# Half of x and the edges on another DMA queue, and eleven dummy products instead of seven, in a graph-attention and ternary-FFN kernel

## Chip, cores and metric

One core of one Trainium2 chip. The metric is the device time of one execution in microseconds, as the median of the runs shown.

## What is computed

96 nodes with 1024 features; a graph-attention block and a feed-forward block with ternary weights, each behind a layer norm and with a residual. Shortened:

```python
h = layernorm(x)                                   # x: 96 x 1024
q, k, v = h @ wq.T + bq, h @ wk.T + bk, h @ wv.T + bv
q2, k2, v2 = (heads(a @ w.T + b) for a, w, b in    # 16 heads of 64
              ((q, wiq, biq), (k, wik, bik), (v, wiv, biv)))
mask = full(-inf); mask[src, dst] = softplus(edge_type_weights)[edge_type - 1]
attn = softmax(q2 @ k2.T / 8 + mask)               # the last of equal edges counts
x = x + (attn @ v2) @ wo.T + bo
h = round(layernorm(x) / act_scale).clip(-127, 127) * act_scale
x = x + h @ (ternary_weight - 1).T + ffn_bias
```

All weights are 1024 x 1024 and arrive as 32-bit values, so eight matrices of 4 MB are read once each.

## The kernel before

**Tiling.** Features lie on the 128 partitions, in T = 8 tiles; the 96 nodes are the columns. A weight matrix is cut into 8 chunks of 512 KB, one for each tile of outputs. Chunk g (0 to 55 for the seven projections in the order wq, wiq, wk, wik, wv, wiv, wo; 56 to 63 for the ternary weights) lands in slot g mod 24 of `slots` and raises `landed[g % 24]`.

**TensorE** (line 399 on) first runs `keep_clock(WAIT_FOR_X)`: dummy products of 512 columns over a scratch tile of zeros, into a bank that nothing reads (line 403). Then come the mean of x over features (line 410, two products, four in the records), and `project(g)` for g = 0 to 47. A projection waits for its chunk, runs 16 products of 128 x 64 weights by 96 columns (32 in the records), and raises `chunk_done`. The first layer takes the centred x, not the normalised one; its results are scaled by 1 / std later. So `project(0)` needs only the chunk and `centred`. Behind `project(2)` stands the variance product (line 442). Behind projections 6, 11, 16 and 21 stand `votes` (line 457), which find for each pair of nodes the last edge. Scores, transposes and weighted values follow between later projections, and behind projection 47 the output projection and the ternary FFN.

**VectorE** adds the two halves of x when each has landed (lines 605 to 610), centres x when the mean is there (614), copies a part of the constants (628), and only then scales the first layer's results by 1 / std (633) and makes the one-hots of the edges (638, 641). **ScalarE** first issues the small constants (317), loads its table, squares the centred x (355), takes the root (357), and later adds biases while it empties the banks. **GpSimd** converts the edges (269) when they have landed, ranks them with the constants (277), and multiplies the one-hots (281).

**Queues.** All transfers but the small constants are issued by SP, in program order, at lines 235 to 248: x half 0, x half 1, chunk 0, edges, chunk 1, const, chunk 2, and then chunks. From chunk 24 on SP waits for the slot to be free (line 243). The semaphores `s_x[0]`, `s_x[1]`, `s_edges`, `s_const` and `s_small` tell of the landings.

Of the kernel before, what the change touches and what calls it, by code (L numbers as in the profile page):

```python
# [16 lines left out]
T = F // P  # L17
# [10 lines left out]
WO = 6 * T  # L28
SLOTS = 24

WAIT_FOR_X = 7
LN_EPS = 1e-5
SCALE = 1.0 / 8.0
QB = 127.0
# [43 lines left out]
def gnn_ffn(nc, x_turned, small, const, edges, w_proj, w_ternary, out):  # L78
    ctx = ExitStack()
    with ctx:  # L80
        def sb(name, shape, dt=F32):
            return ctx.enter_context(nc.sbuf_tensor(name, shape, dt))

        def sem(name):
            return ctx.enter_context(nc.semaphore(name))
# [14 lines left out]
        x_t = sb("x_t", [P, T, N])  # L100
# [31 lines left out]
        edges_sb = sb("edges_sb", [P, 3 * EC], I32)  # L132
# [20 lines left out]
        s_x = [sem("s_x0"), sem("s_x1")]  # L153
# [13 lines left out]
        s_edges = sem("s_edges")  # L167
# [64 lines left out]

        @block.sync
        def _(sp):
            for h in range(2):
                sp.dma_start(x_t[:, 4 * h:4 * h + 4, :], x_turned[:, 4 * h:4 * h + 4, :]).then_inc(s_x[h], 16)  # L236
            for g in range(PROJ + T):
                if g == 1:
                    sp.dma_start(edges_sb[:], edges).then_inc(s_edges, 16)
                if g == 2:  # L240
                    sp.dma_start(const_sb[:], const).then_inc(s_const, 16)
                if g >= SLOTS:
                    sp.wait_ge(chunk_done, g - SLOTS + 1)
                if g < PROJ:
                    sp.dma_start(slots[:, g % SLOTS, :], w_proj[g // T, g % T]).then_inc(landed[g % SLOTS], 16)
                else:
                    sp.dma_start(slots[:, g % SLOTS, :].bitcast(I32),
                                 w_ternary[g - PROJ]).then_inc(landed[g % SLOTS], 16)
            for h in range(2):
                sp.wait_ge(s_fin, 2 * h + 2)  # L250
                sp.dma_start(out[:, 4 * h:4 * h + 4, :], res[:, 4 * h:4 * h + 4, :]).then_inc(s_out, 16)
            sp.wait_ge(s_out, 32)
# [61 lines left out]

        @block.scalar
        def _(act):
            act.dma_start(small_sb[:], small).then_inc(s_small, 16)

            def evacuate(g, dst):
                if g < T:  # L320
                    act.wait_ge(scaled, g + 1)
                    nc.scalar.activation(dst, dst, ACT.Identity, bias=column(BIAS + g)).then_inc(evacuated, 1)
                    return
                act.wait_ge(chunk_done, g + 1)
                nc.scalar.activation(dst, proj_ps[:, g % 2, 0:N], ACT.Identity,  # L325
                                     bias=column(BIAS + g)).then_inc(evacuated, 1)
# [73 lines left out]
        def _(pe):  # L400
            def keep_clock(n):
                for _ in range(n):
                    nc.tensor.matmul(mid[0:N, 3, :], scratch[:, 0:N], scratch[:], start=True, stop=True)

            pe.wait_ge(scratch_ready, 1)
            keep_clock(WAIT_FOR_X)
            pe.wait_ge(pool_step, 1)
            pe.wait_ge(x_summed, 4)
            for c in range(0, P, D):
                mm = nc.tensor.matmul(turn_ps[c:c + D, 0, 0:N], all_mean[:, 0:D], x_all[:], start=True, stop=True)  # L410
            mm.then_inc(s_x_mean, 1)

            def weights_landed(g):
                pe.wait_ge(landed[g % SLOTS], 16 * (g // SLOTS + 1))
# [421 lines left out]
```

## Time and profile before

| | us |
|---|---|
| median of 3 runs | 119.82 |
| lowest, highest | 119.38, 120.47 |
| the profiled execution | 119.5 |
| its span (first to last instruction) | 117.4 |
| TensorE busy | 102.2 (87%) |
| VectorE, ScalarE, GpSimd busy | 57.9, 41.0, 20.7 |
| mean granted TensorE clock over the span | 0.996 |
| read from HBM | 34.18 MB, mean 295 GB/s over the span |

The rows further down come from the one profiled execution. A busy TensorE is not one at its peak: products overlap, and their ends are modelled. PE is TensorE, PEld its weight loads, DVE VectorE, ACT ScalarE, POOL GpSimd, SP SyncE; a q behind a name is that engine's sequencer, which waits and issues DMAs. "issue" is time in which an engine waited for nothing that the profile names.

### The profile page before, as it was taken

To read this page: it belongs to the slowest core of one execution; us is meant where nothing else is said; L and a number is where in the kernel's file an instruction comes from. 1 tells how busy PE (TensorE), PEld (TensorE's weight loads), DVE (VectorE), ACT (ScalarE), POOL (GpSimd) and SP (SyncE) were. 2 spreads that over 40 slices of the span, in tenths; PEclk is the share of its full clock that TensorE was granted. 3 is DMA by queue.
4 is the path that set the end of the run, shared out by engine and by line. 5 is a ranking of instruction groups with operands and counts; after the bars stand their busy time and mean duration, and the time that the engine had idled before them with its cause. 6 is when DMAs were issued, how large, how long until landed. Compare 5 with 4: busy or idle time off the path is not lost.

```text
span 117.4 us, 4743 instructions
## 1 busy us (share of the span) xinstructions
PE 102.2 (87%) x2119; PEld 93.4 (80%) x2119; DVE 57.9 (49%) x148; ACT 41.0 (35%) x119; POOL 20.7 (18%) x33
## 2 busy tenths in 40 slices
PE   6669999789897969697989979999999997996980
PEld 2269999789797959596978979897989897994880
DVE  0580471896504480682002970001889884716862
ACT  5030561613431513322221358662131600792330
POOL 3041036041204900000000023203434000000200
PEclk9999999999999999999999999999999999999998
DMA  3899999999999999999999999999972000000003
GB/s 98 269 331 416 419 410 406 410 403 413 405 406 412 405 406 408 409 405 410 405 410 406 409 409 403 410 408 409 412 316 89 0 6 0 6 0 6 0 6 134
DMA packets 10243, 34.88 MB, mean 297 GB/s; under 512 B 1392, under 2 KB 2032, under 8 KB 10224
## 3 DMA queue, kind: packets, MB, share of 16 engines
q1 hardware_dynamic: 10080, 34.55, 74.7%
q8 instruction: 17, 0.28, 1.0%
q10 hardware_dynamic: 144, 0.04, 0.1%
q14 instruction: 2, 0.02, 0.0%
HBM read 34.18 MB, written 0.39 MB: 295 GB/s over the span
## 4 chain that ended last, share of the span: by engine, by line
PE 73%; issue 8%; DVE 6%; ACT 5%; DMA 4%; SPq 1%; DVEq 0%
PE proj_ps L419 56%; PE mid L419 4%; DMA slots<-in_w_proj 4%; ACT w_bf L384 3%; PE mid L492 2%; PE mid L581 2%; DVE w_sum L738 2%; PE mid L475 2%; PE mid L466 1%; PE turn_ps L482 1%; PE mid L457 1%; PE mid L515 1%; ACT sq L389 1%; DVE res L792 1%; SPq L236 1%
## 5 line engine op out<-in xcount | busy, mean ns | idle before, releaser
L419 PE MATMUL proj_ps<-act_t,slots 128*64 128x96 f32 x768 | 35.0, 247 | 3.6 <-issue 3.5
L419 PEld LDWEIGHTS proj_ps<-act_t,slots 128*64 128x64 f32 x768 | 32.9, 137 | 4.8 <-issue 4.6
L419 PE MATMUL proj_ps<-xn_t,slots 128*64 128x96 f32 x512 | 24.2, 248 | 3.2 <-issue 3.1
L419 PEld LDWEIGHTS proj_ps<-xn_t,slots 128*64 128x64 f32 x512 | 22.1, 137 | 4.6 <-issue 4.1
L651 DVE COPY_PREDICATED winner<-att 96x384 f32<-96x384 uint32 x12 | 9.0, 749 | 9.1 <-ACT att L333 8.3
L325 ACT ACTIVATE qk<-proj_ps,small_sb 128x96 f32<-128x96 f32 x16 | 5.4, 340 | 18.5 <-PE proj_ps L419 18.5
L325 ACT ACTIVATE act_t<-proj_ps,small_sb 128x96 f32<-128x96 f32 x16 | 5.4, 340 | 17.4 <-PE proj_ps L419 17.4
L300 POOL TENSOR_TENSOR att<-att,rsm 96x384 f32<-96x384 f32 x4 | 3.3, 823 | 35.8 <-DVE rsm L725 35.8
L738 DVE TENSOR_REDUCE w_sum<-slots 128x8 f32<-128x1024 f32 x8 | 9.6, 1209 | 0.0
L419 PE MATMUL proj_ps<-x_centred,slots 128*64 128x96 f32 x128 | 7.7, 291 | 1.2 <-DMA slots<-in_w_proj 1.2
L281 POOL TENSOR_TENSOR src_hot<-src_is,vote_w 128x576 bf16<-128x576 bf16 x4 | 4.9, 1214 | 21.9 <-DVE src_is L641 21.9
L419 PEld LDWEIGHTS proj_ps<-x_centred,slots 128*64 128x64 f32 x128 | 7.2, 171 | 1.6 <-DMA slots<-in_w_proj 1.5
L419 PE MATMUL proj_ps<-out_t,slots 128*64 128x96 f32 x160 | 7.3, 246 | 0.0
L715 DVE SCALAR_TENSOR_TENSOR att<-mid,mask 96x384 f32<-96x384 f32 x4 | 2.2, 549 | 10.2 <-PE mid L466 10.1
L419 PEld LDWEIGHTS proj_ps<-out_t,slots 128*64 128x64 f32 x160 | 6.8, 137 | 0.0
L325 ACT ACTIVATE v_t<-proj_ps,small_sb 128x96 f32<-128x96 f32 x8 | 2.7, 340 | 10.3 <-PE proj_ps L419 10.3
L340 ACT ACTIVATE att<-att,neg_max 96x96 f32<-96x96 f32 x16 | 5.8, 362 | 0.0
L419 PE MATMUL mid<-x_centred,slots 128*64 128x96 f32 x128 | 5.6, 246 | 0.0
L419 PEld LDWEIGHTS mid<-x_centred,slots 128*64 128x64 f32 x128 | 5.4, 137 | 0.0
L307 POOL TENSOR_SCALAR w_bf<-slots 128x1024 bf16<-128x1024 int32 x4 | 4.2, 1043 | 6.6 <-DMA slots<-in_w_ternary 6.6
L389 ACT ACTIVATE sq<-y 128x96 f32<-128x96 f32 x8 | 2.2, 275 | 8.7 <-DVE y L764 8.6
L725 DVE RECIPROCAL rsm<-ssm 96x4 f32<-96x4 f32 x4 | 0.7, 171 | 9.1 <-ACT att L340 9.1
(121 smaller groups left out, 122.8 us busy)
## 6 DMA issues: line engine op xcount, KB each, us to landing
slots<-in_w_proj SPq DMA_DIRECT2D x56, 512.0 KB, 15.6
slots<-in_w_ternary SPq DMA_DIRECT2D x8, 512.0 KB, 15.9
x_t<-in_x_turned SPq DMA_DIRECT2D x2, 192.0 KB, 2.6
out<-res SPq DMA_DIRECT2D x2, 192.0 KB, 1.9
const_sb<-in_const SPq DMA_DIRECT2D x1, 160.5 KB, 5.9
edges_sb<-in_edges SPq DMA_DIRECT2D x1, 36.0 KB, 4.9
small_sb<-in_small ACTq DMA_DIRECT2D x1, 34.5 KB, 2.8
```

The lines of the kernel that those rows point to most:

```text
L281: nc.gpsimd.tensor_tensor(src_hot[:], src_is[:], vote_w[:, i * VC:(i + 1) * VC].unsqueeze(2).to_broadcast([P, VC, N]), ALU.mult).then_inc( ...
L300: nc.gpsimd.tensor_tensor(att[:, heads, :], att[:, heads, :], rsm[:, heads].unsqueeze(2).to_broadcast([N, HG, N]), ALU.mult).then_inc(s_at ...
L307: nc.gpsimd.tensor_scalar(w_bf[:, j, :], slots[:, g % SLOTS, :].bitcast(I32), -1.0, 1.0, ALU.add, ALU.mult).then_inc(wbf_pool, 1)
L325: nc.scalar.activation(dst, proj_ps[:, g % 2, 0:N], ACT.Identity, bias=column(BIAS + g)).then_inc(evacuated, 1)
L340: last = nc.scalar.activation(att[:, a, :], att[:, a, :], ACT.Exp, bias=neg_max[:, a:a + 1], accum_out=ssm[:, a:a + 1])
L384: nc.scalar.activation(w_bf[:, j, :], slots[:, g % SLOTS, :].bitcast(I32), ACT.Copy, bias=-1.0).then_inc(wbf_act, 1)
L389: nc.scalar.activation(sq[:, o, :], y[:, o, :], ACT.Square).then_inc(squares, 1)
L419: mm = nc.tensor.matmul(bank[c:c + D, :], slots[:, g % SLOTS, k * P + c:k * P + c + D], operand[:, k, :], start=(k == 0), stop=(k == T - 1))
L475: mm = nc.tensor.transpose(mid[0:N, g, i * N:(i + 1) * N], att[:, g * HG + i, :], ident[0:N, 0:N])
L492: mm = nc.tensor.matmul(mid[D * par:D * par + D, 2 * (u % 2), 0:N], v2[:, h * D:(h + 1) * D], att_t[:, a, :], start=True, stop=True)
L651: nc.vector.copy_predicated(winner[:], new.bitcast(U32), new).then_inc(votes_kept, 1)
L738: nc.vector.tensor_reduce(w_sum[:, j, :], slots[:, g % SLOTS, :].rearrange("p (k o) -> p k o", k=T), AX.X, ALU.add).then_inc(sums, 1)
```

## The change

SP issues only the first half of x, then the weights at once; the constants go in front of chunk 3 instead of chunk 2. ScalarE's queue issues the second half of x, then the small constants, then the edges. TensorE runs eight dummy products instead of seven ahead of the mean of x, and three more behind it, ahead of the first projection. Nothing else changes, and no wait is added or taken away.

```diff
--- before.py
+++ after.py
@@ -28,7 +28,8 @@
 WO = 6 * T
 SLOTS = 24
 
-WAIT_FOR_X = 7
+WAIT_FOR_X = 8
+WAIT_FOR_WEIGHTS = 3
 LN_EPS = 1e-5
 SCALE = 1.0 / 8.0
 QB = 127.0
@@ -232,12 +233,9 @@
 
         @block.sync
         def _(sp):
-            for h in range(2):
-                sp.dma_start(x_t[:, 4 * h:4 * h + 4, :], x_turned[:, 4 * h:4 * h + 4, :]).then_inc(s_x[h], 16)
+            sp.dma_start(x_t[:, 0:4, :], x_turned[:, 0:4, :]).then_inc(s_x[0], 16)
             for g in range(PROJ + T):
-                if g == 1:
-                    sp.dma_start(edges_sb[:], edges).then_inc(s_edges, 16)
-                if g == 2:
+                if g == 3:
                     sp.dma_start(const_sb[:], const).then_inc(s_const, 16)
                 if g >= SLOTS:
                     sp.wait_ge(chunk_done, g - SLOTS + 1)
@@ -314,7 +312,9 @@
 
         @block.scalar
         def _(act):
+            act.dma_start(x_t[:, 4:T, :], x_turned[:, 4:T, :]).then_inc(s_x[1], 16)
             act.dma_start(small_sb[:], small).then_inc(s_small, 16)
+            act.dma_start(edges_sb[:], edges).then_inc(s_edges, 16)
 
             def evacuate(g, dst):
                 if g < T:
@@ -409,6 +409,7 @@
             for c in range(0, P, D):
                 mm = nc.tensor.matmul(turn_ps[c:c + D, 0, 0:N], all_mean[:, 0:D], x_all[:], start=True, stop=True)
             mm.then_inc(s_x_mean, 1)
+            keep_clock(WAIT_FOR_WEIGHTS)
 
             def weights_landed(g):
                 pe.wait_ge(landed[g % SLOTS], 16 * (g // SLOTS + 1))
```

## Rows read from the trace of the kernel before

**Rows 1.** The chain that ended last, on the page: shares by engine

```profile
PE 73%; issue 8%; DVE 6%; ACT 5%; DMA 4%; SPq 1%; DVEq 0%
```

**Rows 2.** Timeline of 0 to 20 us: start, us, engine, line, operation [idle before]

```profile
0.72 0.40 ACTq L317 DMA_DIRECT2D small_sb<-in_small  x1
...
0.72 0.86 SPq L236 DMA_DIRECT2D x_t<-in_x_turned  x2
...
1.17 3.22 PE L403 MATMUL mid<-scratch 128*96 128x512 bf16 x7 [1.17 <-DVE scratch L600]
...
1.63 0.42 SPq L245 DMA_DIRECT2D slots<-in_w_proj  x1
...
3.40 0.80 DVE L605 TENSOR_TENSOR x_pair<-x_t 128x192 f32<-128x192 f32 x2 [2.27 <-DMA x_t<-in_x_turned]
...
4.62 0.26 DVE L610 TENSOR_TENSOR x_all<-x_pair 128x96 f32<-128x96 f32 x1
...
5.03 0.59 PE L410 MATMUL turn_ps<-x_all,all_mean 128*64 128x96 f32 x4 [0.63 <-DVE x_all L610]
...
8.98 0.21 DVE L628 COPY winner<-const_sb 96x96 f32<-96x96 f32 x1 [0.27 <-DMA const_sb<-in_const]
...
16.47 1.15 POOL L281 TENSOR_TENSOR src_hot<-src_is,vote_w 128x576 bf16<-128x576 bf16 x1 [7.06 <-DVE src_is L641]
```

**Rows 3.** The chain that ended last, in order of time: start us, us, what

```profile
1.63 5.16 DMA slots<-in_w_proj
...
6.83 4.70 PE proj_ps L419 x64
11.54 1.32 PE mid L419 x32
...
16.98 1.32 PE proj_ps L419 x32
...
18.70 4.11 PE proj_ps L419 x96
22.81 1.20 issue
...
36.27 5.49 PE proj_ps L419 x126
41.77 1.08 issue
...
81.17 0.09 issue
```

**Rows 4.** Windows: stretch, busy us of each engine (instructions), PEclk, DMA share, GB/s

```profile
3.25:4.50 1.25, 1.14 (x3) 0.20 (x1) 0.99 (x3) 0.00 (x0) 0.00 (x0) 1.00 0.60 146
8.50:20.00 11.50, 11.50 (x256) 11.33 (x254) 3.94 (x12) 4.02 (x10) 3.56 (x5) 1.00 1.03 414
10.50:10.75 0.25, 0.25 (x8) 0.25 (x6) 0.00 (x0) 0.00 (x0) 0.00 (x0) 1.00 0.92 377
10.75:11.00 0.25, 0.25 (x12) 0.25 (x10) 0.00 (x0) 0.00 (x0) 0.00 (x0) 1.00 1.09 442
```

**Rows 5.** Waits of TensorE: for what, us in total, times, longest

```profile
PE proj_ps L419 <- issue: 6.6, 8, 1.2
PE proj_ps L419 <- DMA slots<-in_w_proj: 1.2, 1, 1.2
```

**Rows 6.** DMA queues, 14.8 to 15.0 us: packets, MB, share of 16 engines

```profile
q8 instruction: 1, 0.02, 33.2%
```

**Rows 7.** Line 245, issue of chunk 6: ns and start, then time to landing

```profile
L245 SPq DMA_DIRECT2D slots<-in_w_proj x1: 582/582/582, 6.6 to 6.6; - x1
...
DMA to landing us min/median/max: 8.8/8.8/8.8
```

**Rows 8.** Line 245, issue of chunk 7: ns and start, then time to landing

```profile
L245 SPq DMA_DIRECT2D slots<-in_w_proj x1: 707/707/707, 7.2 to 7.2; - x1
...
DMA to landing us min/median/max: 10.6/10.6/10.6
```

## The prediction

> **What bounds the kernel now.** I read the page first. Its chain of work that ended last is 73% TensorE and 8% "issue" [rows 1]: look for what lets TensorE run and what stops it, not at the half-idle engines. The DMA engines are busy too, at 414 GB/s from 8.5 us on [rows 4]; whether TensorE waits for weights has to be read chunk by chunk.
>
> The timeline of the first 7 us [rows 2] is the part that is edited. SP issues both halves of x, then chunk 0. TensorE runs seven dummy products from 1.17 to 4.39, stands until the mean of x at 5.03 to 5.62, and stands again until 6.83, when chunk 0 has landed, at 1.63 + 5.16 = 6.79 [rows 3]. So the first wait is for weights, not for x.
>
> The chain in order of time [rows 3] then shows the pace. The first two projections (64 products) take 4.70 us; the third takes 1.32 for 32, so two should take 2.64. 2.06 us are lost. The windows [rows 4] show where that ends: the products in a quarter of a microsecond go from 8 to 12 at 10.75 us (the counts hold those still in flight; by the chain's times 1.32 / 32 is 41 ns each, which leaves 45 of the 64 for the 3.92 us before 10.75, 87 ns each). The granted-clock column reads 1.00 on both sides, so the level has to be told from the pace: half of full, 1.2 GHz, before 10.75, and 2.4 GHz after it. Before the rise TensorE had worked without a gap since 6.83; the 3.22 us of dummy products, with the pauses behind them, had not brought the rise.
>
> The third limit is less plain. The waits of TensorE list one wait for weights, the first, and eight stops of "issue" in L419, 6.6 us in all [rows 5]. In the chain they come after 126 products each (36.27 to 41.77 [rows 3]), which with their weight loads are 252 instructions. They stand inside and between projections, without regard to weights. They go with single instruction packets on the DMA queues, of which one starts at 14.8 to 15.0 us [rows 6]. TensorE's program is being fetched block by block, and from one resumption to the next it takes 36.27 to 42.85, that is 6.58 us, of which products fill 5.49. From 22.81 until the last stop at 81.17 (0.09 long) TensorE is paced by these fetches, each asked for when a block has been used up. An early gain outlives them only in so far as it makes that chain of fetches start earlier. The Trainium skill (Runtime: NRT & Kernel Launch, Instruction fetch mechanics) has blocks of 16 KiB, 256 instructions, fetched while the block before runs, at a cost that is "mostly hidden". The trace agrees on the block (252 and a few waits) and not on the cost (6.6 us of stops). By the page, nothing would hold the lead of the first products back; what that gives stands with the rivals.
>
> **The change, part by part.**
>
> *First weights behind half of x.* Chunk 0 takes the issue slot of the second half: 1.63 less 0.47 (the two x issues fill 0.72 to 1.58, 0.43 each, and a gap) is 1.16 [rows 2]. Nothing is taken from the transfers: half of x moves to ScalarE's queue and still shares the DMA engines. How much earlier do chunks land? Below: 0, if the bytes decide. Above: between 3.25 and 4.50, after x and while chunk 0 starts, the engines move 146 GB/s where they later move 414 [rows 4], which wastes 1.25 x (1 - 146/414) = 0.81 us; all of it could go. I take 0.47, the issue time, since that stretch sits just behind the issues. The Trainium skill (DMA: Bandwidth & Descriptors, Issuing engines are not separate DMA queues) says that issuing from a second engine saves only the time to issue. By it 0.47 would be the most; no row before shows a large transfer on ScalarE's queue.
>
> *x itself.* Its second half is issued 0.44 earlier, but VectorE adds the two halves one behind the other (3.40, 0.80 together [rows 2]) and starts when the first is there, which now shares the engines. x_all, done at 4.88, I take as unmoved, the mean of x at 5.03 too.
>
> *Edges and small constants on ScalarE's queue, const behind one more chunk.* ScalarE issues three DMAs (0.40 each [rows 2]) instead of one, so its table load starts 0.8 later; its first work on x waits for the centred x, which VectorE can write only behind the mean at 5.62: covered, 0. Edges come sooner. Const on SP's queue goes behind one more chunk: some 0.8 later in the stream (512 KB at 414 GB/s is 1.27, less 0.47). VectorE's copy of it, which waited for it and started at 8.98 [rows 2], stands in order ahead of the scaling of the first results; these need the third projection and the variance behind it, by the new sum near 11.0. 8.98 + 0.8 = 9.8: covered by about 1 us, and each microsecond beyond would delay the scaling by as much. The votes need GpSimd's one-hots, done at 17.62 [rows 2]; they hang on that same scaling and move up with it: 0.
>
> *Eight dummy products instead of seven, three more behind the mean.* The eighth (3.22/7 = 0.46) ends at 4.85, before 5.03: 0. The three run in TensorE's order ahead of the first projection: 5.62 + 1.38 = 7.0 at the low clock if nothing overlaps, 6.3 at the high one. I take 6.85, the middle, a little to the low side. Chunk 0 would be there at 6.79 - 0.47 = 6.32, so TensorE's own dummies decide the start, and the start itself gains nothing against 6.83. What they buy is that TensorE now has work from 1.17 on with one gap of 0.2 us, where it stood still for 1.9 of the 5.7 us before the first weights.
>
> *The sum.* With the clock up from the start, projections 0 to 5 and the variance product take 6 x 1.32 + 0.17 and end at 14.95, where projection 6 began at 16.98 [rows 3]: a lead of 2.0. Now the weights. Chunk 6 landed at 6.6 + 8.8 = 15.4 [rows 7], chunk 7 at 7.2 + 10.6 = 17.8 [rows 8], a step of 2.4 where 512 KB take 1.27. The odd 1.1 us is the instruction packet, which started at 14.9 [rows 6] and held up one DMA engine, and a chunk is there only when all engines are done. That fetch belongs to the block that ends in the third projection: back from the stop at 22.81, the start of projection 10, two times 126 products. There TensorE now is 2 us sooner, so the packet goes out near 13 and delays chunk 6 as it did chunk 7: 15.4 + 1.1 - 0.47 = 16.0. Projection 6 starts at 16.0, not 14.95, and the next block boundary lies inside it. So the fetch chain starts 16.98 - 16.0 = **0.98 us** earlier. The eight added instructions (four dummies and their weight loads) put every boundary four products earlier in the program; that cancels between asking and resuming. Behind that no product of L419 waits for weights (the one wait in [rows 5] is the first), and every later step hangs on TensorE.
>
> 119.5 (the profiled execution, 117.4 of span and 2.1 around it) less 0.98 is **118.5 us**. That execution lies 0.3 under the median of the three runs, 119.82; I don't add the 0.3, since runs of one kernel spread by 1.1 here. About 1% is what a measurement of this kernel can tell from no change: 118.6 and 121.0 are the borders.
>
> **Rivals.**
> *More than forecast.* Chunk 6 escapes the packet (the DMA engine it falls on is ahead of the others), or the whole idle stretch of 0.81 is recovered. Then projection 6 starts between 14.95 and 15.7, the lead is 1.3 to 2.0, and the time 117.5 to 118.2. If fetches held nothing back, the lead would be that of projection 7, from 18.70 to 17.8 - 0.47 = 17.3: 1.4, the same place (this is what the page on the runtime makes of it). Against it: the 1.1 us on chunk 7 in the trace. 0.20.
>
> *The clock does not rise.* The dummies have a gap in them, and seven of them had brought no rise. If the clock does not rise before 10 us, projections 0 and 1 cost 4.7 again from 6.85, and the lead is 0 to 0.3: 119.2 to 119.5. For it: the first dummies; against: before the rise at 10.75 TensorE had simply been at work since 6.83, and it now is from 1.17 on, but for that gap; and only 1.0 of the 2.06 us is needed. 0.17.
>
> *Slower: x is late behind weights.* The second half of x now shares the engines with chunk 0. If all 512 KB went ahead of it, it would land at 3.8 (the first add's 3.40 and half of 0.80) - 0.44 + 1.27 = 4.6; the sum over x would end at 5.6 in place of 4.88, the mean at 6.4, and the three dummies, which stand in order behind it, at 7.6: the first projection 0.75 late. With the clock up the weights still decide projection 6; it turns into a loss only if the clock does not rise either, 119.5 + 0.75 = 120.3. It decides from x landing after about 4.2 on. 0.08, of which half over 121.0 is generous.
>
> **How the numbers follow.** Forecast 0.55, from 0.5 (no earlier landing) to 1.3 (0.81): 118.2 to 119.0. Faster by over 1% is the rival "more" and somewhat over half of the forecast: 0.20 + 0.32 = 0.52. Slower by over 1% 0.04. The rest, 0.44, is within 1%. The range leaves out the best of "more" and the slow case: 117.5 to 119.6.
>
> **What would show it.** After: products of projections 0 and 1 at 41 ns, 64 in about 2.7 us (right), or 4.7 (clock step wrong). Chunk 0 issued at 1.16 and landing by 6.4 (right). Chunk 6 landing near 16.0, 1.1 late (right), or 14.9 (the rival "more"). The first stop of "issue" ending at 23.0 instead of 24.02, and the last one near 80.3; if the early lead is 1 us and these stand where they stood, the fetch step is wrong. x_all later than 5.2 would mean the slow rival. What would make the number wrong with all steps right: some ten fetches like the one of 6.58 us in a row, whose scatter I can't foresee.

## The result and the profile after

The changed kernel takes **116.19 us** (115.57 to 116.98), the kernel before 119.88 in the same session: a ratio of 0.969, 95% interval 0.961 to 0.977. Faster, as the likelier side of the forecast had it, but by 3.7 us where 1.0 to 1.3 was named, and under the range. Measured once more it was 116.92 against 119.67 (0.976, 0.966 to 0.987), so about 3 us. The profiled execution took 115.81, with a span of 113.7 where it had been 117.4. All ratios here leave out disturbed executions, those that ran longer than the rest of the same kernel, which is why a median and a ratio can disagree.

The timeline of the first microseconds (start, us, engine, line, operation), against [rows 2]:

```profile
0.72 0.38 SPq L236 DMA_DIRECT2D x_t<-in_x_turned  x1
0.72 0.40 ACTq L315 DMA_DIRECT2D x_t<-in_x_turned  x1
...
1.16 1.36 SPq L243 DMA_DIRECT2D slots<-in_w_proj  x3
...
1.17 3.65 PE L403 MATMUL mid<-scratch 128*96 128x512 bf16 x8 [1.17 <-DVE scratch L601]
...
5.12 0.48 PE L410 MATMUL turn_ps<-x_all,all_mean 128*64 128x96 f32 x4 [0.31 <-DVE x_all L611]
...
5.54 0.85 PE L403 MATMUL mid<-scratch 128*96 128x512 bf16 x3
...
6.31 2.86 PE L420 MATMUL proj_ps<-x_centred,slots 128*64 128x96 f32 x64
```

The 64 products of projections 0 and 1 take 2.86 us where [rows 3] has 4.70: 41 ns each behind the first two, the full 2.4 GHz. The three later dummies take 0.85 together where one of the first took 0.46, so the clock rose around the mean of x, after TensorE had been at work since 1.17 with one gap. Two steps of the forecast hold here. The mean has not moved (5.12 against 5.03), and chunk 0 is issued at 1.16.

What does not hold is when the weights land. For chunk 0 (issue in ns and start, then time to landing), and behind it for chunk 6, against [rows 7]:

```profile
L243 SPq DMA_DIRECT2D slots<-in_w_proj x1: 417/417/417, 1.2 to 1.2; - x1
...
DMA to landing us min/median/max: 3.9/3.9/3.9
```

```profile
L243 SPq DMA_DIRECT2D slots<-in_w_proj x1: 849/849/849, 4.6 to 4.6; - x1
...
DMA to landing us min/median/max: 10.8/10.8/10.8
```

Chunk 0 is there at 1.16 + 3.9 = 5.1 instead of 6.8: 1.7 us sooner for an issue 0.47 sooner. Chunk 6 lands at 4.56 + 10.77 = 15.33, as late as before (15.4), although chunk 5 landed at 4.06 + 9.0 = 13.1 where it had been 14.1. That is the step of 2.2 that the forecast moved from chunk 7 to chunk 6: the instruction packet now starts in this stretch (DMA queues, 12.6 to 12.8 us, against [rows 6]):

```profile
q8 instruction: 1, 0.02, 30.4%
```

The windows (stretch, busy us of the engines, PEclk, DMA share, GB/s), against [rows 4]:

```profile
3.25:4.50 1.25, 1.25 (x4) 0.41 (x2) 0.80 (x3) 0.36 (x2) 0.00 (x0) 1.00 1.01 389
8.50:20.00 11.50, 10.88 (x260) 10.42 (x256) 4.95 (x19) 4.89 (x12) 4.18 (x8) 1.00 1.03 413
```

The poor stretch of 146 GB/s is gone; later the rate is the same. Last the chain in order of time (start us, us, what) against [rows 3], and TensorE's waits (us, times, longest) against [rows 5]:

```profile
4.56 10.77 DMA slots<-in_w_proj
...
15.37 1.54 PE proj_ps L420 x32
...
21.34 0.16 issue
...
27.09 0.57 issue
...
57.73 0.94 issue
...
70.85 0.38 issue
```

```profile
PE proj_ps L420 <- issue: 4.8, 8, 0.9
...
PE proj_ps L420 <- DMA slots<-in_w_proj: 0.6, 1, 0.6
```

Projection 6 starts at 15.37 instead of 16.98, a lead of 1.6. The first stop of "issue" ends at 21.50 instead of 24.01, a lead of 2.5; the span is 3.7 shorter. So in this profile the lead grows from step to step, which the forecast did not have, and the stops shrink from 6.6 to 4.8 us. (In a second profile of each kernel they are 7.2 and 6.3 us; further down the lead is read from the instruction packets of several profiles.)

### The profile page after: what moved, and what is told of

The parts are those of the page before. It is cut to its first block, busy times and chain, and to the rows that moved or that the text cites. A ratio compares the mean times of both kernels' runs of the same rounds, so it can differ in the third digit from the quotient of the medians.

```text
span 113.7 us, 4751 instructions
## 1 busy us (share of the span) xinstructions
PE 101.4 (89%) x2123; PEld 91.9 (81%) x2123; DVE 57.8 (51%) x148; ACT 41.0 (36%) x119; POOL 20.7 (18%) x33
## 4 chain that ended last, share of the span: by engine, by line
PE 67%; DMA 9%; DVE 6%; issue 6%; ACT 5%; SPq 3%; DVEq 0%
PE proj_ps L420 54%; DMA slots<-in_w_proj 9%; ACT w_bf L384 3%; SPq L243 2%; PE mid L493 2%; PE mid L582 2%; DVE w_sum L739 2%; PE mid L476 2%; PE mid L467 1%; PE turn_ps L483 1%; PE mid L458 1%; PE mid L516 1%; ACT sq L389 1%; DVE res L793 1%; DVE stat L774 1%
## 5 line engine op out<-in xcount | busy, mean ns | idle before, releaser
L420 PE MATMUL proj_ps<-act_t,slots 128*64 128x96 f32 x768 | 34.8, 247 | 2.1 <-issue 2.1
L298 POOL TENSOR_TENSOR att<-att,rsm 96x384 f32<-96x384 f32 x4 | 3.3, 826 | 34.8 <-DVE rsm L726 34.8
L420 PE MATMUL proj_ps<-x_centred,slots 128*64 128x96 f32 x128 | 5.9, 248 | 0.6 <-DMA slots<-in_w_proj 0.6
L420 PEld LDWEIGHTS proj_ps<-x_centred,slots 128*64 128x64 f32 x128 | 5.4, 137 | 1.3 <-DMA slots<-in_w_proj 0.8
L403 PE MATMUL mid<-scratch 128*96 128x512 bf16 x11 | 4.5, 570 | 1.2 <-DVE scratch L601 1.2
## 6 DMA issues: line engine op xcount, KB each, us to landing
slots<-in_w_ternary SPq DMA_DIRECT2D x8, 512.0 KB, 15.4
```

Source lines behind the costliest of these rows:

```text
L298: nc.gpsimd.tensor_tensor(att[:, heads, :], att[:, heads, :], rsm[:, heads].unsqueeze(2).to_broadcast([N, HG, N]), ALU.mult).then_inc(s_at ...
L420: mm = nc.tensor.matmul(bank[c:c + D, :], slots[:, g % SLOTS, k * P + c:k * P + c + D], operand[:, k, :], start=(k == 0), stop=(k == T - 1))
```

## The experiments

The first theory (A in the first expectations): both early weights and a clock that is up are needed, and the end moves with the fetches. Rivals: the clock alone, or the queues alone.

**Dummies alone.** The kernel before, with eight and three dummies:

```diff
-WAIT_FOR_X = 7
+WAIT_FOR_X = 8
+WAIT_FOR_WEIGHTS = 3
 ...
+            keep_clock(WAIT_FOR_WEIGHTS)
```

> The kernel before with eleven dummy products (eight and three) and its own queues. Theory A (weights that land early and a clock that is up are both needed, and the end moves with the first instruction fetches): clock up by 7 us, projections 0 and 1 at 41 ns a product, but chunk 0 still near 6.8 and chunk 6 at 15.4 or, hit by the fetch, 16.5; lead 0.5 to 0.9, so 119.0 to 119.4. Theory B (the clock alone makes the gain): 116.2 to 117. Theory C (the queues alone): 119.9.

Measured: 117.98, ratio 0.991 (0.987 to 0.994). The products on the timeline of TensorE:

```profile
6.70 2.97 PE L421 MATMUL proj_ps<-x_centred,slots 128*64 128x96 f32 x64
9.83 1.54 PE L421 MATMUL mid<-x_centred,slots 128*64 128x96 f32 x32 [0.15 <-DMA slots<-in_w_proj]
```

The clock is up and 64 products take 2.97, but each chunk is waited for: chunks 0 to 2 landed at 6.66, 8.09 and 9.78, and products began 0.04 later each time. By the ratio the gain is 1.1 us (0.7 to 1.5), so theory B falls: the clock alone does not reach the changed kernel. Theory A had named 119.0 to 119.4, a gain of 0.5 to 0.9; the measured median lies 1 us under that, while the interval of the gain overlaps.

**Queues alone.** The changed kernel with seven dummies and none behind the mean.

```diff
-WAIT_FOR_X = 8
-WAIT_FOR_WEIGHTS = 3
+WAIT_FOR_X = 7
 ...
-            keep_clock(WAIT_FOR_WEIGHTS)
```

> The changed kernel's queues with seven dummy products and none behind the mean, as before. Theory A: chunk 0 near 5.1, first product near 6.0, projections 0 and 1 again in 4.7 us, the clock up near 9.9; lead 0.8, so 119.0. Theory B: 119.9. Theory C: 116.2 to 117.

Median 119.18, ratio 0.988 (0.981 to 0.995). The 64 products take 4.81 us again. That is a gain of 0.7 to 2.3 us, so theory C falls; A's 119.0 lies inside. (What this pair says of the clock stands further down.)

**Which part of the queues.** Half of x alone on ScalarE's queue, edges and constants back in front of chunks 1 and 2; then the other way round, with both halves of x on SP's queue; and, with edges and constants as changed, x as one transfer on SP's queue:

```diff
 # half of x alone
-            act.dma_start(edges_sb[:], edges).then_inc(s_edges, 16)
+                if g == 1:
+                    sp.dma_start(edges_sb[:], edges).then_inc(s_edges, 16)
-                if g == 3:
+                if g == 2:
 # edges and constants alone
-            act.dma_start(x_t[:, 4:T, :], x_turned[:, 4:T, :]).then_inc(s_x[1], 16)
+            sp.dma_start(x_t[:, 4:T, :], x_turned[:, 4:T, :]).then_inc(s_x[1], 16)
 # x in one, chunk 0 behind it
-            sp.dma_start(x_t[:, 0:4, :], x_turned[:, 0:4, :]).then_inc(s_x[0], 16)
+            sp.dma_start(x_t[:], x_turned).then_inc(s_x[0], 16)
```

> The changed kernel with edges and constants back on SP's queue, ahead of chunks 1 and 2 as before; only the second half of x stays on ScalarE's queue, and the eleven dummies stay. If chunk 0 lands at 5.1 because it is second in SP's queue: 5.1 again, chunk 6 within 0.3 of the changed kernel's 15.3, time 116.2 to 116.8. If moving edges and constants is what closed the gap in the transfers: chunk 0 near 6.3, chunk 6 near 16.0, time 117.5 to 118.5.

> The changed kernel with both halves of x on SP's queue again, chunk 0 third in it; edges on ScalarE's queue, constants ahead of chunk 3, eleven dummies. If the place in the queue counts: chunk 0 near 6.7 with the same poor stretch of 150 GB/s from 3.25 to 4.50, time 118 to 119. If the edges and constants count: chunk 0 near 6.3 or sooner, chunk 6 near 15.4, time 116.5 to 117.

> The changed kernel with x as one transfer of 384 KB on SP's queue, chunk 0 second behind it; edges and small constants on ScalarE's queue, eleven dummies. If what counts is that chunk 0 is second in SP's queue: chunk 0 lands near 5.3, no poor stretch from 3.25 to 4.50, time 116 to 116.8. If a second queue for x is needed to fill the engines: a poor stretch again, chunk 0 near 6.5, time 117 to 118.

Half of x alone: 116.35, ratio 0.973 (0.965 to 0.982), chunk 0 at 5.10, as expected if the place counts; chunk 6 at 14.64, 0.7 sooner than in the changed kernel. Edges alone: 117.25, 0.983 (0.975 to 0.992), between the two times that were expected, and chunk 0 as late as before:

```profile
L244 SPq DMA_DIRECT2D slots<-in_w_proj x1: 424/424/424, 1.6 to 1.6; - x1
...
DMA to landing us min/median/max: 5.4/5.4/5.4
```

1.62 + 5.4 = 7.0. x in one: 117.67, 0.976 (0.964 to 0.988), chunk 0 at 1.15 + 4.8 = 5.9. That lies between the two landings expected; the median is the one that a needed second queue would give, the ratio (116.7 of 119.6) the other. The stretch from 3.25 to 4.50 in the last two, edges alone first:

```profile
3.25:4.50 1.25, 1.25 (x4) 0.40 (x2) 0.77 (x3) 0.00 (x0) 0.18 (x1) 1.00 0.95 300
```

```profile
3.25:4.50 1.25, 1.25 (x4) 0.41 (x2) 0.45 (x2) 0.00 (x0) 0.00 (x0) 1.00 1.02 396
```

With chunk 0 third in SP's queue some engines finish their part of it late (300 GB/s; it is complete at 7.0 though half of the 16 engines had their part by 5.2). As the second, no stretch is poor, even with x on SP's queue alone. This points to chunk 0's place in the queue and not to the second queue. Over all profiles chunk 0 landed at 6.2 to 7.0 us in the five where it was third, and at 5.1 to 5.9 in eleven of the thirteen where it was second. In the other two, with the changed kernel's own queues, it landed at 6.3 and 6.4, held back by the last of the 16 engines alone. So the place is worth some 1.4 us between the medians (5.3 and 6.7), and single landings overlap. Why a third transfer ends late no run shows. The intervals of the three times overlap, so they do not tell the parts from each other.

**Are fetches really what paces TensorE?** Two runs answer. In the first, TensorE gets less to do per instruction: in the layers 2 to 4, six of eight products of a projection run over 48 of the 96 columns (a part of the computation is left out).

```diff
+                    cols = 48 if 2 * T <= g < 5 * T and 0 < k < T - 1 else N
-                    mm = nc.tensor.matmul(bank[c:c + D, :], ...
+                    mm = nc.tensor.matmul(bank[c:c + D, 0:cols], ...
```

> The changed kernel with a part of the computation left out: in the three layers 2 to 4 the inner products of a projection (six of eight) run over 48 of the 96 columns, so that TensorE has less work per instruction, and the same number of instructions. If instruction fetches pace the stretch: resumptions stay 6.0 to 6.5 us apart there, the stops grow by what the products lose, time within 0.5 of 116. If TensorE's own work paces it: a block of 126 products falls from 5.5 to about 3.5 to 4.5 us, and the whole by 4 to 8 us.

116.43, ratio 0.971 (0.966 to 0.977): as the changed kernel. TensorE's waits, in a profiled execution of 118.67:

```profile
PE proj_ps L422 <- issue: 11.6, 9, 2.1
```

The work saved came back as stops, 11.6 us where the changed kernel's two profiles have 4.8 and 6.3. The instruction packets 2 to 12 lie 6.24 us apart on average, as far as ever (6.21 in the changed kernel). In the second, SP hands over fewer transfers at a time:

```diff
+                if g >= IN_FLIGHT:          # 4
+                    early = g - IN_FLIGHT
+                    sp.wait_ge(landed[early % SLOTS], 16 * (early // SLOTS + 1))
```

> The changed kernel, but SP issues a chunk only when the fourth chunk before it has landed, so that at most four of them are under way instead of some twelve. Theory A (TensorE is paced by instruction fetches that stand behind weight transfers already handed to the DMA engines): a fetch takes less than the 5.5 us that a block of products lasts, the stops of issue vanish, time 111 to 113. Theory B (a fetch takes its 6.2 us whatever is under way): stops as before, 115.8 to 116.8. If four are too few to keep the engines busy, the rate falls under 400 GB/s and TensorE waits for weights: over 117.

113.8, ratio 0.944 (0.934 to 0.954). The stops fall by half or more:

```profile
PE proj_ps L424 <- issue: 2.4, 4, 1.2
```

So weights that are under way lengthen the fetches, as this run's theory A had it, though the packets still lie 5.9 us apart on average and not under 5.5, and not all stops vanish. The last weights now land late, and the last instruction comes 33.6 us behind packet 12 of the instructions, where it is 32.2 to 32.8 in all runs with more under way (but for the wide products below). Six, three, and four up to chunk 47 with eight behind that:

> As the run with at most four chunks under way, but with six. If the fetch waits behind what is under way: fetches between those of four (5.9 on average) and of twelve (6.2), and the engines a little better used than with four. 112.5 to 114.5. If four was too few for the last weights and six keeps the short fetches: 111.5 to 112.5.

> At most three chunks under way. If a fetch waits behind what is under way: fetches again shorter than with four (5.9 on average), stops nearly gone, but the engines run dry between issues and the last weights land later: 113 to 116.

> As the run with at most four chunks under way, but from chunk 48 on eight, so that the last weights, which came late with four, land sooner. If they were what lengthened the end: packets as with four, the last instruction 32.4 us behind packet 12 and not 33.6, time 112.5 to 113.5. If eight lengthen the last fetches by as much: 113.8.

Six: 116.32, 0.972 (0.960 to 0.983), no gain over the changed kernel; the middle way that was expected did not show. Three: 131.21, 1.097 (1.090 to 1.104), the engines at 301 GB/s and TensorE waiting for weights. Four, then eight: **112.10, 0.937 (0.930 to 0.944)**, faster than both kernels and 0.4 better than expected. Its waits of TensorE in the projections:

```profile
PE proj_ps L424 <- DMA slots<-in_w_proj: 1.2, 3, 0.4
...
PE proj_ps L424 <- issue: 0.6, 2, 0.4
```

The stops of "issue" are down to 0.6 us. The windows of 20 to 80 us, of the changed kernel, of the run with six and of this one:

```profile
20.00:80.00 60.00, 55.16 (x1213) 51.47 (x1208) 26.86 (x65) 22.30 (x79) 9.91 (x9) 1.00 1.03 407
```

```profile
20.00:80.00 60.00, 53.62 (x1182) 50.09 (x1180) 25.55 (x64) 21.97 (x78) 9.90 (x9) 1.00 1.03 407
```

```profile
20.00:80.00 60.00, 57.39 (x1281) 53.90 (x1277) 27.82 (x67) 22.77 (x80) 10.10 (x9) 1.00 0.97 360
```

TensorE is busy for 57.39 of 60 us instead of 55.16, although the DMA engines move 360 GB/s and not 407. My reason was wrong all the same: the last instruction came 33.8 us behind packet 12, no sooner than with four throughout. Nor is a gain over four throughout shown: the intervals of the two ratios overlap. Its packets lie 5.74 us apart and not 5.94, but that difference is there before 70.4 us, when chunk 48, the first that is handled otherwise, is issued; up to there the two programs are the same.

How the weights lengthen a fetch is open. If a packet stood in line behind all chunks handed over, six instead of some twelve should have shortened the line. They did not: behind the end of a stop the next packet starts 3.4 to 3.8 us later with six, 3.5 to 3.9 in the changed kernel, and 2.4 to 3.8 with four. With six the engines move 407 GB/s, as with twelve; with four, 367. So the shorter fetches go with a lower rate; a lower rate with many chunks under way was not tried.

A last try at fewer instructions, one product of 128 weight columns in place of two of 64:

```diff
-                for c in range(0, P, D):
-                    mm = nc.tensor.matmul(bank[c:c + D, :], slots[:, g % SLOTS, k * P + c:k * P + c + D], ...
+                mm = nc.tensor.matmul(bank, slots[:, g % SLOTS, k * P:(k + 1) * P], ...
```

> The changed kernel with the projections' products over all 128 weight columns at once instead of two of 64, which halves their instructions. If fetches pace the middle and a wide product costs no more than two narrow ones: half as many fetches, stops gone there, time 111 to 113. If a wide product costs more than two narrow ones, TensorE's own time rises and the total is above 116.2.

131.71, ratio 1.106 (1.098 to 1.115). The page's chain:

```profile
PE 91%; DVE 3%; DMA 2%; ACT 1%; issue 0%; DVEq 0%
```

The stops are gone, and TensorE's own time is far longer: the products into `proj_ps` from `act_t` are busy for 44.9 us where twice as many narrow ones were for 34.8. So here a wide product costs more than two narrow ones.

**The missing 1.4 us: the eight instructions.** Instruction packets 2 to 12, by their starts on the DMA queues, lay 6.35 us apart on average in the kernel before, and 6.21 in the changed one; ten distances make 1.4 us. The forecast had said that eight more instructions cancel. Five runs: both kernels again; the kernel before with eight more instructions and nothing else; the changed kernel with eight fewer ahead of the second block boundary; and with eight more.

```diff
 # before, eight more: same columns of dummies in all
-            keep_clock(WAIT_FOR_X)
+            keep_clock(5)
+            for _ in range(6):
+                nc.tensor.matmul(mid[0:N, 3, 0:170], scratch[:, 0:N], scratch[:, 0:170], start=True, stop=True)
 # changed, eight fewer: mean and variance of x as one product each
-            for c in range(0, P, D):
-                mm = nc.tensor.matmul(turn_ps[c:c + D, 0, 0:N], all_mean[:, 0:D], x_all[:], start=True, stop=True)
+            mm = nc.tensor.matmul(turn_ps[:, 0, 0:N], all_mean[:], x_all[:], start=True, stop=True)
 # changed, eight more
-            keep_clock(WAIT_FOR_X)
+            keep_clock(4)
+            for _ in range(8):
+                nc.tensor.matmul(mid[0:N, 3, 0:256], scratch[:, 0:N], scratch[:, 0:256], start=True, stop=True)
```

> The kernel before once more, for a second profile. If its longer fetches belong to it: instruction packets 2 to 12 again some 6.35 us apart on average (6.2 in every profile with eleven dummies), the last instruction again 32.4 us behind packet 12. If they are scatter: 6.2 to 6.3, and a span nearer to 116.5.

> The changed kernel once more, beside more runs of the kernel before. Packets 2 to 12 again 6.2 us apart, packet 1 near 12.7, the clock up by 7 us: 116.2. If the clock rises late in some executions, as it did in one profile with the same eleven dummies (10.2 us): packet 1 near 14, and 117.5.

> The kernel before with eleven dummy products in place of seven, five of 512 columns and six of 170, so that their columns are the same in all; TensorE's program is eight instructions longer ahead of everything and nothing else differs. If the place of the block boundaries shortens the fetches: packets 2 to 12 come 6.2 us apart and the time is 118.3 to 118.8. If not: 6.35 apart as in the kernel before, 119.5 to 120.

> The changed kernel with the mean and the variance of x each as one product of 128 columns instead of two of 64: eight instructions fewer ahead of the later block boundaries, which then fall where they fell in the kernel before; queues and dummies as changed. If the place of the boundaries sets the pace of the fetches: packets 2 to 12 6.35 to 6.45 us apart, time 117.5 to 118.3. If not: 6.2 and 116.3 to 116.9.

> The changed kernel with four of its eight first dummies cut into eight of 256 columns: eight instructions more, the same columns. If the place of the boundaries matters by what wait stands behind each: the fetches may become longer or shorter, 6.1 to 6.4 apart, 115.5 to 118. If only the kernel before had an unlucky place: 6.2 and 116.3 to 116.9.

| kernel | us | ratio (95%) | packet 2 | packet 12 | mean distance |
|---|---|---|---|---|---|
| before | 119.88 | | 21.53 | 85.02 | 6.35 |
| before again | 119.2 | | 20.72 | 84.72 | 6.40 |
| before, eight more | 117.78 | 0.983 (0.971 to 0.994) | 20.83 | 83.38 | 6.26 |
| changed | 116.19 | 0.969 (0.961 to 0.977) | 19.13 | 81.22 | 6.21 |
| changed again | 116.92 | 0.976 (0.966 to 0.987) | 19.93 | 82.53 | 6.26 |
| changed, eight more | 116.65 | 0.970 (0.960 to 0.979) | 19.38 | 82.00 | 6.26 |
| changed, eight fewer | 118.47 | 0.989 (0.982 to 0.997) | 20.11 | 84.25 | 6.41 |

Eight instructions alone make the kernel before faster, by 0.7 to 3.5 us of its interval, with the clock still down: its first 64 products are slower than before, since the clock rose only at 12.5 us. (The run of the dummies alone adds the same number of instructions and was executed ten times. If the warm clock costs nothing, its 0.7 to 1.5 us bound the effect better.)

```profile
6.74 5.39 PE L421 MATMUL proj_ps<-x_centred,slots 128*64 128x96 f32 x64 [1.19 <-DMA slots<-in_w_proj]
11.91 1.76 PE L421 MATMUL mid<-x_centred,slots 128*64 128x96 f32 x32
```

Taken away from the changed kernel, they cost about 2 us (0.989 against 0.969 and 0.976) although queues, early chunk 0 (5.12) and clock (64 products in 2.86) stay. Its chain:

```profile
21.46 1.20 issue
...
40.67 1.08 issue
...
60.09 0.67 issue
...
66.93 0.67 issue
...
73.55 0.38 issue
```

The stops stand as long as in the kernel before (1.20, 1.08, 0.67 at the same places of the program), and from the first resumption, 22.66, to the ninth, 73.93, it is 51.27 us; the changed kernel needs 71.23 - 21.50 = 49.73. What differs is when the next packet starts: behind the resumption at 60.76 it takes 4.47 us, in the changed kernel behind 58.67 it takes 3.84. On average of the table's profiles four of the ten distances are longer by 0.3 to 0.6 with the old places, the others equal within 0.1. The profiles of the other runs fit: 6.44 with the old places (queues alone), 6.21 to 6.29 with the new ones (six runs with some twelve or six chunks under way). Eight instructions more on top of the changed kernel change nothing (0.970, 6.26), so of the three places tried only the old one is bad. What behind such a boundary holds the request back was not tried.

## Why the prediction was wrong

**The clock step** was right. 64 products in 2.86 us; 2.7 had been named. In the profile of the changed kernel again the rise came later, at 7.1 us, and the first product stood behind slower dummies until 7.04; packets 2 and 12 came 0.8 and 1.3 us later. The rise differs from one execution to another. What the step is worth is another matter, and there theory A of the first runs, which needed it, finds no support: the dummies alone (0.991) are no better than the eight instructions alone with a cold start (0.983), and queues and dummies with eight instructions fewer (0.989) no better than the queues alone (0.988). These intervals leave about 1% each way, so a gain of up to 1 us by the warm clock is neither shown nor excluded.

**The landing of the weights** was mis-sized. The forecast took 0.47 us, the issue time, with 0.81 as the most. Chunk 0 landed 1.7 sooner, chunk 5 1.0 and chunk 7 1.2 (16.61 against 17.8); with the second profile of each kernel the averages are 1.4, 0.9 and 1.2. The bound of 0.81 counted only the stretch to 4.50, while in the third place of the queue parts of chunk 0 were under way until 6.8. The Trainium skill says that a second issuing engine saves only the issue time (DMA: Bandwidth & Descriptors, Issuing engines are not separate DMA queues). The runs do not contradict it: with x on one queue the landing was early too (5.9).

**Chunk 6 hit by the fetch** was right in kind: 2.2 us behind chunk 5, and projection 6 waits 0.6 us for it. It came at 15.33, not 16.0, which is the landing term again. In the changed kernel again chunk 6 escaped (13.93) and chunk 7 was hit, which is the rival "more"; both happen.

**Fetches pace the middle** was right, and is shown: less work per instruction changes nothing, and four transfers under way instead of twelve change much. All kernels with the weights early enough end 32.2 to 32.8 us behind instruction packet 12. The Trainium skill (Runtime: NRT & Kernel Launch, Instruction fetch mechanics) calls the cost of a block mostly hidden; here that holds only with four chunks under way (0.6 and 2.4 us of stops), and with some twelve the two kernels stand for 4.8 to 7.2 us.

**"The fetch chain starts 0.98 us earlier"** fell short. Packet 2 came 1.6 sooner on average of the two profiles each (21.1 to 19.5), but profiles of one kernel differ by 0.8 in it. Whether the other 0.6 belongs to the landing is open: with eight instructions fewer and the same early chunk 0, packet 2 came at 20.11, a lead of 1.0, as forecast.

**"That cancels"**, of the eight added instructions, is the step that failed outright: it put their effect on the fetches at nothing. The boundaries' place changes how far the fetches lie apart: 6.35 to 6.44 us in the four profiles with the old place, 6.21 to 6.29 with the new ones, 1.4 us over ten. Together: 1.6 + 1.4 = 3.0 us, the difference at packet 12 (84.9 to 81.9, means of two). The forecast had named ten fetches in a row as what could make its number wrong, but as scatter; they repeat with the place. With the old places the whole change is worth 1.3 us by its ratio (0.4 to 2.1), which is close to what had been forecast. That is in part luck, since the landing was taken too small and the clock, which the forecast made a condition, has no share in it that was shown.

The slow rival did not occur: x_all was done at 4.98, under the 5.2 that would have shown it. Its steps can happen: with the same queues x_all was done at 5.35 in the profile of four under way, and at 5.42 in that of the narrow run. There the clock also rose late, at 10.2 us, as the rival had it, and that execution took 118.67 where the run's median is 116.43.

## To carry to other kernels

Where a long straight program streams weights at full rate, look at the stops that no engine explains and count the instructions between them: if the count is constant, TensorE is waiting for its own program. Try handing the DMA engines fewer transfers at a time (four chunks of 512 KB here; three were too few and six no better than all), and an urgent first transfer in second, not third, place of its queue. And when an edit adds even eight instructions to such a program, compare it with a kernel that has just those.

## What was not expected of the hardware

- The place of a block boundary, moved by eight instructions, changed the distance of the fetches by 0.14 us on average and the time by 1.7% (ratio 0.971 to 0.994).
- The first weights landed at 6.2 to 7.0 us in third place of a queue, and at 5.1 to 5.9 in second place in eleven of thirteen profiles.
- Between four and six transfers under way lay 2.5 us (113.8 and 116.32), between four and three 17 us.
